# Four one-hot comparisons of a graph-attention tile, given a tile of ones as a second tensor source

## The chip, the cores and the metric

One core of one Trainium2 chip runs the whole program in one launch. The metric is the device time of an execution in microseconds (us). TensorE (PE, with PEld for its weight loads), VectorE (DVE), ScalarE (ACT), GpSimd (POOL) and SyncE (SP) each run their own instruction stream and meet at semaphores.

## The reference, cut to what matters

Four graph networks run one after the other over a graph of 3125 nodes and 103125 edges (sorted by target), each followed by a residual add and a layer norm:

```python
x = _layernorm(x + _L0_gnn_ref(x, edge_index, edge_attr_16, ...))      # graph attention
x = _layernorm(x + _L1_gnn_ref(x, src, dst))                           # three propagations
x = _layernorm(x + _L2_gnn_ref(x, edge_attr_64, edge_index, ...))      # three rounds of messages
x = _layernorm(x + _L3_gnn_ref(edge_index, x))                         # three propagations
```

The change lies in the first of them:

```python
attn = a_src_node[src] + a_dst_node[dst] + edge_attr @ W_edge
attn = jnp.where(attn >= 0, attn, 0.2 * attn)
attn_max = jnp.zeros((n, H)).at[dst].max(attn)
attn = jnp.exp(attn - attn_max[dst])
attn_sum = jnp.zeros((n, H)).at[dst].add(attn)
msg = h[src] * (attn / (attn_sum[dst] + 1e-8))[:, :, None]
out = jnp.zeros((n, H, HD)).at[dst].add(msg)
```

In the same pass over the edges the kernel also counts, for every pair of nodes, how many edges join them. That matrix of counts (`adj`) serves the propagations of the second and fourth network as a matrix product. The one-hot tiles of this change are one factor of those counts.

## The kernel before, in words

The edges are cut into 202 tiles of 512 edges: 128 partitions by J = 4 edges. Because the edges are sorted by target, the targets of a tile lie in a window of W = 24 nodes. The attention pass (`attention_phase`) goes over the tiles in a software pipeline written out by hand. `pipeline` gives each engine an ordered list of steps with lags, so that in one turn VectorE handles `build` of tile t, `attend` of tile t-2, `weigh` of tile t-7 and so on. Buffers come in rings of R = 10 or in pairs. The order on an engine is the order of that list, and nothing reorders it.

What a turn does on each engine:

- GpSimd (`gather`, L530): four indirect DMA instructions fetch the source nodes' rows (`s_rows`), one for each j. It waits for the index from ScalarE and for `s_msg` of the tile ten back (`msg_ok`), and otherwise runs ahead of the others by up to the ring.
- VectorE, in this order: `add_counts` (L576), `exponent` (L605), `mask_maxima` (L600), `attend` (L562, L565, L567; L562 waits for the gathered rows), `merge` (L589), `take_maxima` (L596), `reduce` (L580, L582), `weigh` (L610), `build` (L442, L552, L555) and `add` (L618). Every ten tiles, ahead of `add_counts`, it loads a batch of window bases into registers (L90).
- `build` makes, for each j, the tile `s_ohkey` of 128 x 600 float16. Column c of an edge's row is 1 where c equals that edge's key (window offset times 25 plus source block), and 0 elsewhere. The input `iota_key` is a float16 tile with 0 to 599, and the key is a float32 value per partition. These four instructions a tile are what the change edits.
- TensorE (`count`, L694) multiplies `s_ohsrc` by `s_ohkey`, in two halves of 300 columns, into `ps_counts`, which `add_counts` adds to `adj`. Its first work of a turn that waits for VectorE's last is `scatter` (L735), which waits for `add` (L618).
- ScalarE makes the source one-hots (`s_away` L643, `s_ohsrc` L648), copies transposed tiles out of PSUM, and does the exponentials.

`s_ohkey` is a pair of buffers: `build` of tile t writes over the tile that `count` of t-2 has read, which `add_counts` in the same turn has waited for.

Of the kernel before, what the change touches and what calls it, by code (L numbers as in the profile page):

```python
# [4 lines left out]
F32, BF16, F16, I32 = mybir.dt.float32, mybir.dt.bfloat16, mybir.dt.float16, mybir.dt.int32  # L5
F8 = mybir.dt.float8e4
ALU = mybir.AluOpType
ACT = mybir.ActivationFunctionType
AX = mybir.AxisListType
P = 128  # L10
J = 4
CH = P * J
W = 24
# [426 lines left out]
def one_hot(dve, S, G, out, t):  # L440

    return dve.tensor_tensor(out, G.rel[:, bass.ds(t, 1), :].rearrange("p o j -> p (o j)").unsqueeze(2).broadcast_to([P, J, W]),  # L442
                             G.window[:, :].unsqueeze(1).broadcast_to([P, J, W]), ALU.is_equal)
# [19 lines left out]
def attention_phase(nc, S, G, table0, tableA, edge_attr_16):  # L463
# [5 lines left out]
    with ExitStack() as ctx:  # L469
        sb = lambda name, shape, dt: ctx.enter_context(nc.sbuf_tensor(name, shape, dt))  # L470
# [21 lines left out]
        away = pair(lambda q: sb(f"s_away{q}", [P, J, P], F16))  # L492
        ohsrc = pair(lambda q: sb(f"s_ohsrc{q}", [P, J, P], F16))
        ohkey = pair(lambda q: [sb(f"s_ohkey{q}_{j}", [P, S.NB * W], F16) for j in range(J)])
        key, tmp, valid = (sb(n, [P, S.T, J], F32) for n in ("s_key", "s_tmp", "s_valid"))

        ps_t, ps_s, ps_m, ps_x, ps_e, ps_w = (pb("ps_" + n) for n in ("turned", "scores", "masked", "maxima", "spread", "sums"))
# [8 lines left out]
        with nc.Block() as block:  # L506
# [28 lines left out]
            def _(dve):  # L535

                link = Chain(dve, vch)
                for a in msg[0:2]:
                    link(dve.memset(a[:, :, C0:C0 + 1], 1.0))
                link(dve.tensor_scalar(key[:, :, :], G.rel[:, :, :], G.window[:, 0:1], None, ALU.subtract))  # L540
# [8 lines left out]
                def build(t, q, i):  # L549
                    one_hot(dve, S, G, oh[q][:, :, :], t).then_inc(oh_ok, 1)  # L550
                    dve.wait_ge(win_in[q], 16 * (i + 1))
                    dve.tensor_tensor(winbd[q][:, :, :], win[q][:, :].unsqueeze(1).broadcast_to([JW, J, H]),  # L552
                                      G.blockmask[0:JW, :, :].broadcast_to([JW, J, H]), ALU.mult).then_inc(winbd_ok, 1)
                    for j in range(J):
                        ins = dve.tensor_scalar(ohkey[q][j][:, :], G.iota_key[:, :], key[:, bass.ds(t, 1), j], None, ALU.is_equal)  # L555
                    ins.then_inc(key_ok, 1)

                def attend(t, q, i):
# [55 lines left out]
                def add(t, q, i):  # L614
# [9 lines left out]

                pipeline(dve, S.T, [(2, add_counts), (7, exponent), (6, mask_maxima), (2, attend), (4, merge), (5, take_maxima),
                                    (3, reduce), (7, weigh), (0, build), (8, add)], R, windows)
                next_window(dve, G, moved_on)

# [918 lines left out]
def gnn_program(nc, x, src, dst, edge_attr_16, edge_attr_64, W_node, W_edge, attn_src, attn_dst, ln_gamma, ln_beta,  # L1547
# [12 lines left out]
    with ExitStack() as ctx:  # L1560
# [46 lines left out]
        with ExitStack() as edge_ctx:  # L1607
# [3 lines left out]
            with ExitStack() as first:  # L1611
                fsb = lambda name, shape, dt: first.enter_context(nc.sbuf_tensor(name, shape, dt))
                G.iota_key, G.maxima = fsb("iota_key", [P, S.NB * W], F16), fsb("maxima", [H, S.NP], F32)
                G.src_r, G.src_b, G.src_neg = (fsb(n, [P, S.T, J], F32) for n in ("src_r", "src_b", "src_neg"))
                setup_phase(nc, S, G, x, src, dst, copies)
                attention_weights_phase(nc, S, G)
                project_phase(nc, S, G, "0", G.w0[0:D + 1, :], D + 2 * H, [(0, C0, table0), (C0, C0 + H, tableA)])
                passes = nc.values_load(G.control[0:1, 0:1], min_val=1, max_val=S.NW)
                sweeps = nc.values_load(G.control[0:1, 1:2], min_val=1, max_val=2)
                first_window_phase(nc, S, G, "M", [G.maxima[:, :]])  # L1620
                with nc.Fori(0, sweeps):

                    first_window_phase(nc, S, G, "S", [G.acc[:, :], G.adj[:, :, :]])
                    with nc.Fori(0, passes):
                        attention_phase(nc, S, G, table0, tableA, edge_attr_16)
# [94 lines left out]
```

## Time and profile before

| | us |
|---|---|
| runs | 5223.1 median of 3 (5210.79 to 5223.27) |
| profiled execution | 5225.47 |
| its span | 5223.7 |
| busy PE | 3951.0 (76%) |
| busy POOL | 3344.2 (64%) |
| busy DVE | 2119.8 (41%) |
| busy ACT | 1508.2 (29%) |

The busy times are averages over stages of very different nature. The attention pass is about the first quarter of the span: its first gather starts at 122.8 us, and its last 1363.7 us into the span. The rest (message rounds and propagations) holds no instruction that the change touches. So the numbers to read are those of the window between about 120 and 1370 us.

### The profile page before, as it was taken

What the parts mean: (1) busy time and instruction counts of PE and PEld (TensorE: products, weight loads), DVE (VectorE), ACT (ScalarE), POOL (GpSimd) and SP (SyncE); (2) the same over time, 40 slices, a digit from 0 to 9 for tenths busy, and PEclk for the clock granted to TensorE, in tenths of its full rate; (3) what the DMA queues carried; (4) which work ended last, traced back from release to release, by engine and by line L of the source; (5) the groups of instructions that cost most, each with busy time, mean ns of one, the idle gap of its engine ahead of it and who ended that gap; (6) DMA issues with size and microseconds to landing.
All of it is one profiled execution on the core that took longest, in us unless ns stands there. A gap on an engine that the chain in (4) does not pass through costs nothing. (4 is left out here: it accounts for less than half of the span.)

```text
span 5223.7 us, 95405 instructions
## 1 busy us (share of the span) xinstructions
PE 3951.0 (76%) x24092; PEld 3319.3 (64%) x24092; DVE 2119.8 (41%) x7628; ACT 1508.2 (29%) x5434; POOL 3344.2 (64%) x3357
## 2 busy tenths in 40 slices
PE   2888888888595555555566777777768888888888
PEld 1777777777494444444445666666657777777778
DVE  5777777777753111111122222222232222222285
ACT  0444444444321111111112333333312222222251
POOL 1887888888303777777736777777627777777400
PEclk9655655555596555555557777877855555555589
DMA  1111111111001222222214333333322222222100
GB/s 26 31 29 29 29 29 29 29 29 29 18 2 32 53 53 53 52 53 52 53 28 115 109 109 108 110 108 108 98 67 82 82 82 83 81 82 83 45 2 8
DMA packets 357980, 300.31 MB, mean 57 GB/s; under 512 B 192767, under 2 KB 305643, under 8 KB 357757
## 3 DMA queue, kind: packets, MB, share of 16 engines
q0 software_dynamic: 103424, 160.72, 12.5%
q1 hardware_dynamic: 251298, 136.66, 9.4%
q8 instruction: 65, 1.06, 0.1%
q14 instruction: 159, 1.29, 0.1%
q10 hardware_dynamic: 3034, 0.56, 0.1%
HBM read 259.63 MB, written 38.03 MB: 57 GB/s over the span
## 5 line engine op out<-in xcount | busy, mean ns | idle before, releaser
L530 POOL DMA_INDIRECT s_rows<-table,s_index x808 | 996.0, 1233 | 246.9 <-issue 238.3
L694 PE MATMUL ps_counts<-s_ohkey,s_ohsrc 128*128 128x300 f16 x1616 | 400.6, 422 | 84.8 <-issue 82.7
L694 PEld LDWEIGHTS ps_counts<-s_ohkey,s_ohsrc 128*128 128x128 f16 x1616 | 211.8, 140 | 197.9 <-issue 86.9
L643 ACT ACTIVATE s_away<-iota_p,src_neg 128x128 f16<-128x128 f16 x808 | 257.7, 389 | 0.7
L555 DVE TENSOR_SCALAR s_ohkey<-iota_key,s_key 128x600 f16<-128x600 f16 x808 | 248.3, 368 | 0.0
L735 PEld LDWEIGHTS ps_sums<-s_oh,s_msg 128*69 128x69 f32 x1616 | 197.7, 212 | 35.8 <-DVE acc L618 26.5
L654 ACT COPY s_ohT<-ps_turned 96x128 f32<-96x128 f32 x202 | 52.7, 261 | 540.4 <-PE ps_turned L685 540.4
L735 PE MATMUL ps_sums<-s_oh,s_msg 128*69 128x24 f32 x1616 | 195.5, 269 | 15.3 <-DVE acc L618 15.3
L1012 PE MATMUL ps_p<-parts,adj 128*128 128x192 bf16 (+1 forms) x1875 | 168.3, 251 | 42.7 <-DVE parts L1090 41.1
L576 DVE TENSOR_TENSOR adj<-adj,ps_counts 128x600 f32 x202 | 155.7, 771 | 92.4 <-issue 90.3
L1012 PEld LDWEIGHTS ps_p<-parts,adj 128*128 128x128 fp8e4 x1875 | 162.0, 138 | 49.1 <-issue 40.9
L712 PE MATMUL ps_masked<-ident,s_masked 128*96 128x128 f32 x808 | 188.7, 378 | 0.0
L1309 POOL DMA_INDIRECT e_rows0C<-table_c,e_index0C x136 | 131.7, 968 | 71.9 <-issue 39.3
L1012 PE MATMUL ps_p<-adj,adjT 128*128 128x192 bf16 (+1 forms) x1875 | 166.1, 249 | 4.0 <-DVE adj L1090 3.1
L1012 PEld LDWEIGHTS ps_p<-adj,adjT 128*128 128x128 fp8e4 x1875 | 159.5, 98 | 10.6 <-DVE adj L1090 6.9
L1309 POOL DMA_INDIRECT e_rows1C<-table_c,e_index1C x136 | 132.3, 973 | 41.4 <-issue 39.6
L1309 POOL DMA_INDIRECT e_rows3C<-table_c,e_index3C x136 | 132.2, 972 | 41.4 <-issue 41.1
L1309 POOL DMA_INDIRECT e_rows2C<-table_c,e_index2C x136 | 132.1, 971 | 41.5 <-issue 41.5
L1309 POOL DMA_INDIRECT e_rows0B<-src_table,e_index0B x136 | 130.0, 956 | 41.9 <-issue 39.9
L1309 POOL DMA_INDIRECT e_rows3B<-src_table,e_index3B x136 | 129.7, 954 | 41.4 <-issue 41.1
L1309 POOL DMA_INDIRECT e_rows1B<-src_table,e_index1B x136 | 129.6, 953 | 41.5 <-issue 40.2
L1309 POOL DMA_INDIRECT e_rows2B<-src_table,e_index2B x136 | 129.3, 951 | 41.5 <-issue 40.2
(708 smaller groups left out, 11632.2 us busy)
## 6 DMA issues: line engine op xcount, KB each, us to landing
s_rows<-table,s_index POOLq DMA_INDIRECT x808, 2.4
s_ea<-in_edge_attr_dram SPq DMA_DIRECT2D x201, 32.0 KB
e_ea0A<-in_edge_attr_dram SPq DMA_DIRECT2D x34, 128.0 KB
e_ea1A<-in_edge_attr_dram SPq DMA_DIRECT2D x34, 128.0 KB
e_ea2A<-in_edge_attr_dram SPq DMA_DIRECT2D x34, 128.0 KB
e_ea0B<-in_edge_attr_dram SPq DMA_DIRECT2D x34, 128.0 KB
e_ea1B<-in_edge_attr_dram SPq DMA_DIRECT2D x34, 128.0 KB
e_ea2B<-in_edge_attr_dram SPq DMA_DIRECT2D x34, 128.0 KB
```

Source lines behind the costliest of these rows:

```text
L530: pool.indirect_dma_start(rows[q][:, j, :], None, table0, bass.IndirectOffsetOnAxis(ap=index[q][:, j:j + 1], axis=0)).then_inc(rows_in[q], 16)
L555: ins = dve.tensor_scalar(ohkey[q][j][:, :], G.iota_key[:, :], key[:, bass.ds(t, 1), j], None, ALU.is_equal)
L576: dve.tensor_tensor(window, window, counts, ALU.add).then_inc(adj_ok, 1)
L643: ins = act.activation(away[q][:, j, :], G.iota_p[:, :], ACT.Abs, bias=G.src_neg[:, bass.ds(t, 1), j])
L654: act.copy(ohT[q][:, :], ps_t[0:JW, 0:P]).then_inc(evac, 1)
L694: ins = pe.matmul(ps_a[:, 512 * k:512 * k + HALF], ohsrc[q][:, j, :], ohkey[q][j][:, k * HALF:(k + 1) * HALF], start=(j == 0), stop=(j == ...
L712: ins = pe.transpose(ps_m[0:H * W, j * P:(j + 1) * P], masked[q][:, j, :, :].rearrange("p h w -> p (h w)"), G.ident[:, :])
L735: ins = pe.matmul(ps_w[0:C0 + 1, 0:W], msg[q][:, j, :], oh[q][:, j, :], start=(j == 0), stop=(j == J - 1))
L1012: ins = pe.matmul(ps[n % NPS][:, 0:n_cols], weights[:, b, m * P:(m + 1) * P], parts[(k - 1) % 2][:, b, 0:n_cols], start=(b == 0), stop=(b ...
L1309: pool.indirect_dma_start(rows[q][:, j, :], None, table, bass.IndirectOffsetOnAxis(ap=index[q][:, j:j + 1], axis=0)).then_inc(rows_in[q], 16)
```

## The change

A tile of ones, `s_ones_key`, of the shape and type of `iota_key`, is set once before the pipeline starts. Each of the four comparisons with one tensor input (`tensor_scalar`, key equal to column) becomes `scalar_tensor_tensor` with two: it compares, and multiplies the outcome by the ones. The values written are the same.

```diff
+        ones_key = sb("s_ones_key", [P, S.NB * W], F16)
...
+                link(dve.memset(ones_key[:, :], 1.0))
...
                     for j in range(J):
-                        ins = dve.tensor_scalar(ohkey[q][j][:, :], G.iota_key[:, :], key[:, bass.ds(t, 1), j], None, ALU.is_equal)
+                        ins = dve.scalar_tensor_tensor(ohkey[q][j][:, :], G.iota_key[:, :], key[:, bass.ds(t, 1), j], ones_key[:, :],
+                                                       ALU.is_equal, ALU.mult)
                     ins.then_inc(key_ok, 1)
```

On VectorE, ahead of the pipeline, the order before is:

```order
-L539 MEMSET s_msg 128x4 x2
-L540 TENSOR_SCALAR s_key<-rel,window 128x808
```

and now:

```order
+L539 MEMSET s_ones_key 128x600
+L541 MEMSET s_msg 128x4 x2
+L542 TENSOR_SCALAR s_key<-rel,window 128x808
```

One instruction is added there; the lines below it move by two or three.

In `build` of a tile, on VectorE, the order before is (`s_ohkey_0` to `s_ohkey_3` are the four tiles, `s_ones_key` is the new tile):

```order
L552 TENSOR_TENSOR s_winbd<-s_win,blockmask 96x16
L555 TENSOR_SCALAR s_ohkey_0<-iota_key,s_key 128x600
L555 TENSOR_SCALAR s_ohkey_1<-iota_key,s_key 128x600
L555 TENSOR_SCALAR s_ohkey_2<-iota_key,s_key 128x600
L555 TENSOR_SCALAR s_ohkey_3<-iota_key,s_key 128x600
```

and now:

```order
L554 TENSOR_TENSOR s_winbd<-s_win,blockmask 96x16
L557 SCALAR_TENSOR_TENSOR s_ohkey_0<-iota_key,s_key,s_ones_key 128x600
L557 SCALAR_TENSOR_TENSOR s_ohkey_1<-iota_key,s_key,s_ones_key 128x600
L557 SCALAR_TENSOR_TENSOR s_ohkey_2<-iota_key,s_key,s_ones_key 128x600
L557 SCALAR_TENSOR_TENSOR s_ohkey_3<-iota_key,s_key,s_ones_key 128x600
```

No instruction has moved; four of each tile are of another kind, and waits and semaphores are as they were.

## Rows read from the trace of the kernel before

**Rows 1.** Windows: stretch and its length, busy time by engine, granted clock.
```profile
200.00:400.00 200.00, 177.50 (x1028) 146.31 (x1027) 152.23 (x588) 87.87 (x320) 160.63 (x130) 0.59 0.15 29
800.00:1000.00 200.00, 175.72 (x1046) 145.25 (x1047) 151.93 (x588) 88.65 (x324) 160.66 (x130) 0.60 0.15 29
```

**Rows 2.** Lines, 0 to 1400 us: group, count, busy us, mean ns, idle before.
```profile
L530 POOL DMA_INDIRECT s_rows<-table,s_index x808 | 996.0, 1233 | 246.9 <-issue 238.3 <-ACT s_index L635 5.8 <-DVE s_msg L610 2.7
```

**Rows 3.** Sources L530 and L555: duration min/median/max in ns, first and last start.
```profile
L530 POOL DMA_INDIRECT s_rows<-table,s_index x808: 940/944/2712, 122.8 to 1363.7; - x162
L555 DVE TENSOR_SCALAR s_ohkey<-iota_key,s_key x808: 356/366/507, 129.6 to 1358.5; 128x600 f16<-128x600 f16 x162
```

**Rows 4.** Waits, 120 to 1370 us: total us, times, longest.
```profile
DVE s_score L562 <- DMA s_rows<-table,s_index: 150.5, 118, 2.2
DVE adj L576 <- issue: 90.3, 19, 6.7
DVE s_mrep L596 <- DVE maxima L589: 32.2, 194, 0.2
...
PEld ps_sums L735 <- DVE acc L618: 26.0, 40, 0.7
```

**Rows 5.** Timeline around 700 us: start, length (us), instruction, [idle before].
```profile
705.72 2.26 POOL L530 DMA_INDIRECT s_rows<-table,s_index  x1 [0.30 <-issue]
705.86 0.16 DVE L552 TENSOR_TENSOR s_winbd<-s_win,blockmask 96x16 f32<-96x16 f32 x1
705.94 1.22 DVE L555 TENSOR_SCALAR s_ohkey<-iota_key,s_key 128x600 f16<-128x600 f16 x4
...
707.09 0.17 DVE L618 TENSOR_TENSOR acc<-acc,ps_sums 69x24 f32 x1
...
708.29 0.94 POOL L530 DMA_INDIRECT s_rows<-table,s_index  x1 [0.31 <-issue]
...
709.43 0.17 DVE L562 TENSOR_TENSOR s_score<-ps_scores,s_rows 128x16 f32<-128x16 f32 x1 [1.33 <-DMA s_rows<-table,s_index]
709.54 0.95 POOL L530 DMA_INDIRECT s_rows<-table,s_index  x1 [0.30 <-issue]
...
709.85 0.56 DVE L567 TENSOR_TENSOR s_masked<-s_rows,s_oh 128x384 f32<-128x384 f32 x1
...
710.33 0.16 DVE L589 TENSOR_TENSOR maxima<-maxima,ps_maxima 4x24 f32 x1
```

**Rows 6.** Timeline of VectorE at a batch of register loads and after it.
```profile
732.04 0.17 DVE L618 TENSOR_TENSOR acc<-acc,ps_sums 69x24 f32 x1
738.85 0.78 DVE L576 TENSOR_TENSOR adj<-adj,ps_counts 128x600 f32 x1 [6.63 <-issue]
...
742.56 1.22 DVE L555 TENSOR_SCALAR s_ohkey<-iota_key,s_key 128x600 f16<-128x600 f16 x4
...
747.41 1.22 DVE L555 TENSOR_SCALAR s_ohkey<-iota_key,s_key 128x600 f16<-128x600 f16 x4
...
752.27 1.22 DVE L555 TENSOR_SCALAR s_ohkey<-iota_key,s_key 128x600 f16<-128x600 f16 x4
```

**Rows 7.** Sources of other VectorE operations: min/median/max ns, first and last start.
```profile
L565 DVE SCALAR_TENSOR_TENSOR s_rows<-s_score x202: 174/175/181, 134.4 to 1367.2; 128x16 f32<-128x16 f32 x101
L1100 DVE SCALAR_TENSOR_TENSOR y<-feat,y x75: 224/224/226, 1439.4 to 1598.3; 128x64 f32<-128x64 f32 x75
L1070 DVE SCALAR_TENSOR_TENSOR feat<-agg,scale,feat x50: 284/285/289, 1495.1 to 1598.0; 128x64 f32<-128x64 f32 x50
L567 DVE TENSOR_TENSOR s_masked<-s_rows,s_oh x202: 557/558/624, 134.6 to 1367.4; 128x384 f32<-128x384 f32 x101
L798 DVE TENSOR_TENSOR centred<-y,mean x3: 1824/1824/1826, 1608.1 to 5208.3; 128x1600 f32<-128x1600 f32 x3
```

**Rows 8.** Line of the large fill before the pass, 0 to 1400 us.
```profile
L327 DVE MEMSET adj<- 128x20000 uint32 x1 | 16.7, 16725 | 4.1 <-issue 4.1
L327 DVE MEMSET maxima<- 4x3200 f32 x1 | 2.7, 2725 | 0.6 <-issue 0.6
```

## The prediction

> **What bounds the kernel now.** I read the windows first, because busy shares over the whole span mix stages. In the attention pass POOL is busy 160.6 of every 200 us, PE 175.7 to 177.5, DVE about 152, ACT 88 [rows 1]. No engine is full by busy time, and PE looks fullest. The line of the gathers corrects this: 808 POOL instructions have 996.0 us busy and 238.3 us of idle time put down to issue, 0.30 us ahead of nearly each [rows 2]. Four instructions a tile with these gaps, (996.0 + 246.9) / 202, make 6.15 us. The pass makes a tile every (1358.5 - 129.6) / 201 = 6.11 us, from the first and last start of the comparisons [rows 3]. So POOL runs back to back and sets the pace. The waits say the same from the other side: DVE's largest wait is for gathered rows, 150.5 us in 118 times, while POOL waits for others only 5.8 + 2.7 us [rows 2, 4]. PE is late for nobody.
>
> Why does a gather take 1233 ns in the mean when its median is 944 and its minimum 940 [rows 2, 3]? The timeline shows which are long: one started at 705.72 takes 2.26 us, and the block of four comparisons runs from 705.94 to 707.16 beside it; the next, at 708.29, is back at 0.94 [rows 5]. The excess is 4 x (1233 - 944) = 1.16 us a tile, about the 1.15 us for which the block keeps the engine (705.94 to the start of the next instruction, 707.09). A gather makes no progress while the comparisons run. One at 709.54 takes 0.95 us although L567, an operation with two tensors in SBUF, runs beside it from 709.85 to 710.41 [rows 5]. So one-source comparisons hold the gather up, and an operation with two sources does not.
>
> The Trainium skill ("SBUF — State Buffer", section "SBUF: two separate sides") says that VectorE and GpSimd share a pair of ports, locked for a whole instruction by a VectorE operation in a two-port mode, and by one with two SBUF inputs only against a GpSimd operation that reads SBUF. The first half agrees with 2.26 us beside the block; whether a gather counts as such a reader is a rival below.
>
> **The slack on DVE.** A turn after a batch of register loads has no wait for rows: block to block takes 747.41 - 742.56 = 4.85 us, and again 4.86 [rows 6]. A batch adds 90.3 / 19 = 4.75 us once in ten tiles, 0.45 a tile over the 202 [rows 4]. By the sum over the pass, 6.11 - 150.5 / 202 (0.745) = 5.37 us is what DVE needs per tile with no wait for rows; 4.86 + 0.45 = 5.31 agrees. So DVE has 0.74 us of slack a tile.
>
> **The change part by part.**
>
> *The four comparisons.* The trace has no `scalar_tensor_tensor` on float16 and none of 600 columns. What it has [rows 7]: with a constant, 16 columns take 175 ns and 64 take 224, which is 1.02 ns a column; with a value per partition, as here, 64 columns take 285. Long operations with two sources have the same slope: 384 columns 558, 1600 columns 1824, so (1824 - 558) / 1216 = 1.041 ns. At one column in 1.041 ns the new one takes 285 + 536 x 1.041 = 843 ns, against a median of 366 [rows 3]. Instructions overlap at their ends. Four of 366 ns span 1.22 us, so one starts every (1220 - 366) / 3 = 285 ns, 81 before the last one's end; L567 (558 ns, next start 0.48 us later) gives 78 [rows 5]. I take 843 - 81 = 762 ns from start to start. The block then keeps DVE for 3.05 us, not 1.14: +1.91 us a tile, +385 us over 202 tiles.
>
> Bounds: from below, two float16 columns a cycle, 762 - 312 = 450 ns (half the slope over 600 columns), which gives +0.66 us a tile, +133 us; the outermost end is no change from 285 ns, +0. From above, half the slope's rate, 762 + 625 = 1387 ns, +4.41 us a tile, +890 us. I take 762, because every row with this operation or with two SBUF tensors runs at the full 1.04 ns, and none of them runs faster.
>
> The Trainium skill speaks for both ends. "Vector Engine (DVE) Microarchitecture Reference", section "Points that are easy to get wrong", says that scalar-tensor-tensor with two SBUF sources that are not bfloat16 runs at half throughput; the 1.02 ns a column of rows 7 are float32 and show no halving, so the trace disagrees there, and by the rule the sum would be 5964. "VectorE: DVE Perf Modes", section "What auto-detection actually checks", says that the engine takes two 16-bit elements a cycle if every tensor is 16-bit with unit step, capped by what is enabled for the operation; no row here shows such an operation with two sources, and by that rule the sum would be 5206.
>
> *The gathers.* With two sources I expect the block no longer to stop them: 944 + 305 ns (246.9 us over 808 is 305) is 1.249 us, 5.00 a tile in place of 6.15. POOL then leads DVE until it is stopped by `msg_ok` ten tiles back, and the rows are there when L562 asks. Freed POOL time of 1.15 us a tile is worth nothing, since DVE takes over as the bound.
>
> *What DVE loses in waits.* It absorbs all its waiting for rows first: -150.5 us. New pace: 5.37 + 1.91 = 7.28 us a tile. What is queued behind the block is `add` (L618), for which PE's `scatter` waits (26.0 us already) [rows 4], so PE starts each turn later by the same amount and then idles. PE's work is 177.5 / 200 x 6.11 = 5.42 us a tile at a granted clock of 0.59 [rows 1]; at the lower level, 1.2 GHz (0.50), it would be 6.4 at most, still under 7.28. ACT needs 2.7. Neither ends a turn. The 32.2 us of waits inside DVE and the 90.3 us of register loads stay; they lie in the 5.37.
>
> *The fill of ones.* 600 columns once, on DVE's path before the first build. 20000 columns take 16.7 us and 3200 take 2.7 [rows 8], so at 0.84 to 0.85 ns each it is 0.5 us, and 0.6 with its wait.
>
> *Other stages.* Nothing in them changes.
>
> **The sum.** 5225.5 (the profiled execution's own time, span 5223.7) + 385 - 150.5 + 0.6 = 5461. That execution stood 2.4 us above the median of the runs, so against 5223.1 I forecast 5458 us, 4.5% slower.
>
> **The rivals.**
>
> *A, two columns a cycle (the side of not slower).* Each comparison starts 450 ns after the last, and the gathers are no longer held. DVE needs 5.37 + 0.66 = 6.03 us, POOL 5.00. The pass ends when DVE does: +133 - 150.5 = -17 us, 5206. It decides when the added time on DVE is less than the slack, which is when a comparison starts less than 285 + 745 / 4 = 471 ns after the last. For it: source, ones and output are all float16 and dense, and the old comparisons were quicker than one column in 1.04 ns (366 ns for 600). Against it: none of the scalar-tensor-tensor rows is quicker than that slope, but they are float32, so this stays open.
>
> *B, the block still stops the gathers.* If the new operations hold what a gather needs for their whole length, POOL needs 5.00 + 3.05 = 8.05 us a tile, above DVE's 7.28, and the pass takes (8.05 - 6.11) x 202 = +392 us: 5615. For it: this is what the old block does. Against it: gathers beside L567 keep 0.94 us, and L567 itself, 557/558/624 ns, is hardly ever delayed [rows 3, 5, 7].
>
> *C, half rate.* DVE at 5.37 + 4.41 = 9.78 us a tile, +890 - 150.5 + 0.6 = +740 us: 5964. Against it: the slopes of rows 7.
>
> *D, the cost is hidden.* If slack on DVE were much larger than 0.74 us, for instance because batches of register loads run under the longer block, the time would rise less. At most the block's added 1.91 us could hide in each of 19 batches, -36 us: 5422. The batch stands behind the block and `add` [rows 6], so some of this is possible.
>
> **How the numbers follow.** Forecast, with a little of D in it: 0.82, its own range 5420 to 5490 (754 or 770 ns a comparison is 7 us either way; D gives the low end, a turn with a new wait of 0.15 us on PE the high end). A 0.06, B 0.07, C 0.02, something I don't see 0.03. The range runs from 5418 to 5616, to take in B; A and C stay out. A difference under 0.3% (16 us) could not be told from no change. Slower holds the forecast, B, C and most of the rest: 0.92. A lies at -0.33%, on the border: faster 0.05, same 0.03.
>
> **What would show it.** In the profile of the changed kernel: the comparisons' median, 843 ns (530 says A, about 1470 says C). The gathers' mean back at 944 to 960 ns (near 1.7 us says B). DVE's wait for gathered rows near 0 in place of 150.5, and POOL waiting for `s_msg` or the index in place of issue gaps. DVE about 90% busy in the pass, from 76%; PE's wait for L618 up from 26 us to over 200. First to last comparison 201 x 7.28 = 1463 us. The forecast is wrong if the comparisons are not near 843 ns, or if they are and DVE still waits for rows.

## The result, and the profile after

The changed kernel takes 5588.7 us (median of 4 runs, 5581.34 to 5592.35) against 5216.9 us before: a ratio of 1.0712, 95% interval 1.0695 to 1.0728. It is 372 us slower. The forecast was 5458, or 235 us slower. The time lies in the stated range only because that range was stretched to take in rival B (5615); the forecast's own range, 5420 to 5490, is missed by 99 us. The profiled execution took 5581.34 us, its span is 5579.6.

The windows of the attention pass (stretch, its length, busy PE, PEld, DVE, ACT and POOL with counts, granted clock, DMA share, GB/s) answer to [rows 1]:

```profile
200.00:400.00 200.00, 157.29 (x785) 123.27 (x784) 161.46 (x443) 67.55 (x242) 169.83 (x100) 1.00 0.14 22
800.00:1000.00 200.00, 159.34 (x798) 124.69 (x797) 162.85 (x448) 69.24 (x247) 169.83 (x100) 1.00 0.14 22
```

POOL has gone up from 160.6 to 169.8 us of 200, and DVE from 152 to 162 only, though its work has grown. DVE at 81% is not the full engine that the forecast had (90%). The lines and sources of the two groups that matter (count, busy us, mean ns, idle before; then min/median/max ns, first and last start) answer to [rows 2, 3]:

```profile
L531 POOL DMA_INDIRECT s_rows<-table,s_index x808 | 1361.8, 1685 | 246.9 <-issue 233.2 <-ACT s_index L638 10.4 <-DVE s_msg L613 3.4
L557 DVE SCALAR_TENSOR_TENSOR s_ohkey<-iota_key,s_key,s_ones_key x808: 825/831/836, 131.7 to 1725.2; 128x600 f16<-128x600 f16 x162
```

A comparison takes 831 ns, close to the 843 of the forecast. The gathers, expected back at 944 to 960 ns, have gone from 1233 to 1685 ns in the mean. Four of them with their gaps of 0.306 us make 4 x (1.685 + 0.306) = 7.96 us a tile. The pass makes a tile every (1725.2 - 131.7) / 201 = 7.93 us. So POOL still sets the pace, now 1.81 us a tile later. From the first to the last comparison that is 364.6 us, against 355.9 between the two profiled spans: the loss lies in this pass.

The waits (total us, times, longest) answer to [rows 4]:

```profile
PEld ps_sums L738 <- DVE acc L621: 263.5, 176, 2.0
...
DVE s_score L565 <- DMA s_rows<-table,s_index: 173.8, 117, 3.0
...
DVE adj L579 <- issue: 55.4, 18, 4.9
```

DVE's wait for gathered rows was to vanish and has grown from 150.5 to 173.8 us. The register loads ahead of L579 cost 55.4 us in place of 90.3. PE's wait for the last step of DVE's turn rose from 26 to 263.5 us, as the forecast had it.

The timeline (start, length in us) of one turn answers to [rows 5]:

```profile
706.63 0.41 DVE L613 TENSOR_TENSOR s_msg<-s_rows,s_msg 128x256 f32<-128x256 f32 x1
706.97 0.25 DVE L442 TENSOR_TENSOR s_oh<-rel,window 128x96 f32<-128x96 f32 x1
706.98 4.15 POOL L531 DMA_INDIRECT s_rows<-table,s_index  x1 [0.30 <-issue]
707.13 0.16 DVE L554 TENSOR_TENSOR s_winbd<-s_win,blockmask 96x16 f32<-96x16 f32 x1
707.22 3.09 DVE L557 SCALAR_TENSOR_TENSOR s_ohkey<-iota_key,s_key,s_ones_key 128x600 f16<-128x600 f16 x4
710.24 0.17 DVE L621 TENSOR_TENSOR acc<-acc,ps_sums 69x24 f32 x1
...
711.44 0.94 POOL L531 DMA_INDIRECT s_rows<-table,s_index  x1 [0.31 <-issue]
```

One gather takes 4.15 us. It ends at 711.13, 0.82 us after the block of comparisons (710.31). An undisturbed gather takes 0.94, so this one had done about 0.12 us of work when it was stopped (at 707.10, while L442 ran), and did the other 0.82 when the block was over. The comparisons with two tensor sources stop it until the block ends, as those with one source did.

### The profile page after: what moved, and what is told of

It is laid out like the page before. It is cut to its first block and busy times, and to the rows that moved or that the text cites. A ratio compares the mean times of both kernels' runs of the same rounds, so it can differ in the third digit from the quotient of the medians.

```text
span 5579.6 us, 95406 instructions
## 1 busy us (share of the span) xinstructions
PE 4147.4 (74%) x24092; PEld 3424.1 (61%) x24092; DVE 2502.7 (45%) x7629; ACT 1515.3 (27%) x5434; POOL 3700.4 (66%) x3357
## 5 line engine op out<-in xcount | busy, mean ns | idle before, releaser
L531 POOL DMA_INDIRECT s_rows<-table,s_index x808 | 1361.8, 1685 | 246.9 <-issue 233.2
L557 DVE SCALAR_TENSOR_TENSOR s_ohkey<-iota_key,s_key,s_ones_key 128x600 f16<-128x600 f16 x808 | 624.9, 831 | 0.0
L697 PE MATMUL ps_counts<-s_ohkey,s_ohsrc 128*128 128x300 f16 x1616 | 438.5, 452 | 59.5 <-issue 48.8
L738 PE MATMUL ps_sums<-s_oh,s_msg 128*69 128x24 f32 x1616 | 227.3, 292 | 212.5 <-DVE acc L621 212.5
L697 PEld LDWEIGHTS ps_counts<-s_ohkey,s_ohsrc 128*128 128x128 f16 x1616 | 226.6, 150 | 184.8 <-issue 61.2
L715 PE MATMUL ps_masked<-ident,s_masked 128*96 128x128 f32 x808 | 219.7, 428 | 0.0
L579 DVE TENSOR_TENSOR adj<-adj,ps_counts 128x600 f32 x202 | 155.5, 770 | 55.6 <-issue 55.4
```

The source lines that it names most:

```text
L531: pool.indirect_dma_start(rows[q][:, j, :], None, table0, bass.IndirectOffsetOnAxis(ap=index[q][:, j:j + 1], axis=0)).then_inc(rows_in[q], 16)
L557: ins = dve.scalar_tensor_tensor(ohkey[q][j][:, :], G.iota_key[:, :], key[:, bass.ds(t, 1), j], ones_key[:, :], ALU.is_equal, ALU.mult)
L579: dve.tensor_tensor(window, window, counts, ALU.add).then_inc(adj_ok, 1)
L697: ins = pe.matmul(ps_a[:, 512 * k:512 * k + HALF], ohsrc[q][:, j, :], ohkey[q][j][:, k * HALF:(k + 1) * HALF], start=(j == 0), stop=(j == ...
L715: ins = pe.transpose(ps_m[0:H * W, j * P:(j + 1) * P], masked[q][:, j, :, :].rearrange("p h w -> p (h w)"), G.ident[:, :])
L738: ins = pe.matmul(ps_w[0:C0 + 1, 0:W], msg[q][:, j, :], oh[q][:, j, :], start=(j == 0), stop=(j == J - 1))
```

## The experiments

Theory 1, formed from this trace: a gather needs something early in its life, about 0.12 us after its start, that a VectorE operation with two tensor inputs in SBUF holds, like the old one-source comparison. If the gather asks during a run of such operations that follow each other without a gap, it waits for the run's end. Theory 2, its rival: any long gapless stretch of VectorE does that, wherever the inputs lie. Both explain the result.

Each ratio below is against the kernel before, run beside that experiment: 5226.7 us beside e1 to e4, 5214.8 us beside e5 to e8.

**One column of ones, in SBUF and in PSUM.** The two kernels differ only in where the second source lies. To free a PSUM bank, the outputs of scores and of spread share one in both, with two waits more.

```diff
# e1_column_sbuf, against the changed kernel
+        ones_key = sb("s_ones_key", [P, 1], F32)
...
-                        ... key[:, bass.ds(t, 1), j], ones_key[:, :],
+                        ... key[:, bass.ds(t, 1), j], ones_key[:, 0:1].broadcast_to([P, S.NB * W]),
...
+                    dve.wait_ge(scored, min(t + 6, S.T) if isinstance(t, int) else t + 6)     # exponent
...
+                    pe.wait_ge(score_ok, min(t + 5, S.T) if isinstance(t, int) else t + 5)    # spread_maxima
# e2_column_psum, against e1_column_sbuf
-        ones_key = sb("s_ones_key", [P, 1], F32)
+        ps_ones = pb("ps_ones")
+        ones_key = ps_ones[:, 0:1]
...
```

> The changed kernel with the tile of ones replaced by one float32 column of ones in SBUF that is read again for each of the 600 columns; the outputs of scores and of spread share one PSUM bank, with the two waits that this needs (so that its twin has a bank free). Theory 1 (an operation with two tensor inputs in SBUF holds a gather, and a gather that asks in a run of such operations waits for the run's end): comparisons 831 ns, gathers 1.69 us in the mean, about 5589 us, 10 us either way for the shared bank. Theory 2 (any long, gapless stretch of VectorE holds the gathers, wherever the inputs are): the same 5589. It is the control of the next run. If the stepping over a whole tile mattered, gathers would fall to 1.0 us and the time to about 5460.

> As the run before it, but the column of ones lies in PSUM: the same operation, with one tensor input in SBUF. The comparisons should take 831 ns or up to 60 more. Theory 1: a gather is no longer held by the block, only by the 0.7 us of operations with two SBUF inputs ahead of it; gathers 0.95 to 1.1 us in the mean, VectorE's wait for gathered rows below 20 us, 5450 to 5510 us (VectorE alone at 7.25 to 7.5 us a tile). Theory 2: gathers stay at 1.69 us and the time at about 5589 us, like its control.

Measured: 5636.4 us in SBUF (ratio 1.0789, 1.0771 to 1.0807) and 5401.3 us in PSUM (1.0337, 1.0319 to 1.0354). Sources and lines of the twin in SBUF:

```profile
L557 DVE SCALAR_TENSOR_TENSOR s_ohkey<-iota_key,s_key,s_ones_key x808: 828/832/839, 129.3 to 1769.7; 128x600 f16<-128x600 f16 x162
L531 POOL DMA_INDIRECT s_rows<-table,s_index x808: 942/947/4572, 122.3 to 1775.4; - x162
L531 POOL DMA_INDIRECT s_rows<-table,s_index x808 | 1408.1, 1743 | 247.0 <-issue 238.7 <-DVE s_msg L614 4.3 <-ACT s_index L639 4.0
```

and of the twin in PSUM:

```profile
L558 DVE SCALAR_TENSOR_TENSOR s_ohkey<-iota_key,s_key,ps_ones x808: 824/828/834, 130.2 to 1538.5; 128x600 f16<-128x600 f16 x162
L532 POOL DMA_INDIRECT s_rows<-table,s_index x808: 938/944/1500, 123.3 to 1520.1; - x162
L532 POOL DMA_INDIRECT s_rows<-table,s_index x808 | 804.5, 996 | 594.3 <-DVE s_msg L615 251.4 <-issue 201.3 <-ACT s_index L640 141.5
```

The operation costs VectorE the same (832 and 828 ns), but with its second source in PSUM the longest gather is 1.50 us in place of 4.57, the mean 996 ns in place of 1743, and POOL waits 251.4 us for `s_msg`: it runs ahead. Theory 2 falls. The time is below the 5450 to 5510 us that were expected, because VectorE needs less for a tile than was assumed (below). A second finding is in the PSUM twin's longer gathers:

```profile
656.25 0.56 DVE L571 TENSOR_TENSOR s_masked<-s_rows,s_oh 128x384 f32<-128x384 f32 x1
656.30 1.32 POOL L532 DMA_INDIRECT s_rows<-table,s_index  x1 [0.30 <-issue]
```

L571 is L567 of the kernel before, the operation from which the prediction read that two sources do no harm. This gather started 0.05 us after it, ended at 657.62, and 657.62 - 0.82 = 656.80 is where L571 ends. So L571 does hold a gather that asks while it runs. The one in [rows 5] began 0.31 us before it and had its access behind it.

The PSUM twin is also the kernel that the forecast had in mind: comparisons of 762 ns from start to start with free gathers. It makes a tile every (1538.5 - 130.2) / 201 = 7.01 us where the forecast said 7.28.

The twin in SBUF is 48 us slower than the changed kernel (40 by the two ratios), outside the 10 us that were allowed for the shared bank. Its gathers average 1743 ns in place of 1685, and 4 x 58 ns over 202 tiles make 47 us of it; 200 gathers took over 2 us, against 187. Why is open. The bank, the waits and the repeated column weren't separated.

**Half the dose.** Two of the four comparisons get the ones.

```diff
# e5_two_of_four, against the changed kernel
+                        if j < 2:
                             ins = dve.scalar_tensor_tensor(ohkey[q][j][:, :], ...
+                        else:
+                            ins = dve.tensor_scalar(ohkey[q][j][:, :], G.iota_key[:, :], key[:, bass.ds(t, 1), j], None, ALU.is_equal)
```

> Two of the four comparisons with the tile of ones, two as before, in one block. The block lasts 2 x 0.755 + 2 x 0.285 = 2.08 us. Theory 1 (a gather waits for the end of the run): excess of the gathers 2.05 us a tile, POOL 7.05 us, VectorE only 6.3, so POOL bounds: gathers 1.46 us in the mean and 5400 to 5425 us, half of the whole change. If VectorE's added time were the cause by itself: 5225 - 150 + 190 = 5265 us.

Measured: 5408.4 us (1.0368, 1.0351 to 1.0386). Lines and source:

```profile
L531 POOL DMA_INDIRECT s_rows<-table,s_index x808 | 1185.1, 1467 | 246.9 <-issue 234.4 <-ACT s_index L641 7.1 <-DVE s_msg L616 5.5
L558 DVE SCALAR_TENSOR_TENSOR s_ohkey<-iota_key,s_key,s_ones_key x404: 828/833/839, 131.2 to 1547.4; 128x600 f16<-128x600 f16 x135
```

A tile takes (1547.4 - 131.2) / 201 = 7.05 us, and the time lies in the expected range, 5400 to 5425. Half of the change costs about half of the loss, through the gathers: 1467 ns against 1.46 us expected.

**The comparisons spread over the turn.** Same instructions, no longer side by side, for two sources (e3) and for one (e4).

```diff
# e3_spread_two_source against the changed kernel, e4_spread_one_source against the kernel before
...
+                def compare(j):
+                    def step(t, q, i):
+                        ins = dve....(ohkey[q][j][:, :], ...)
+                        if j == J - 1:
+                            ins.then_inc(key_ok, 1)
+                    return step
...
-                pipeline(dve, S.T, [(2, add_counts), (7, exponent), (6, mask_maxima), (2, attend), (4, merge), (5, take_maxima),
-                                    (3, reduce), (7, weigh), (0, build), (8, add)], R, windows)
+                pipeline(dve, S.T, [(2, add_counts), (0, compare(0)), (7, exponent), (6, mask_maxima), (0, compare(1)), (2, attend), (4, merge),
+                                    (5, take_maxima), (0, compare(2)), (3, reduce), (7, weigh), (0, build), (8, add), (0, compare(3))], R, windows)
```

> The changed kernel with its four comparisons spread over VectorE's turn: after the addition of counts, after the masked maxima, after the taking of maxima and after the addition of messages, each with an operation on PSUM behind it. Same instructions, same sizes. Theory 1: a run now lasts one comparison, so a gather is held 0.76 us at most, about 0.2 in the mean; POOL needs 5.9 us a tile or less, VectorE bounds at 7.25, 5450 to 5480 us. Rival (each comparison costs the gathers its whole length wherever it stands): POOL 7.96 us a tile, gathers 1.69 us, about 5589 us.

> The kernel before (one-source comparisons of 366 ns) with its four comparisons spread over VectorE's turn in the same way. Theory 1: a gather is held 0.29 us at most by one of them, gathers 1.0 to 1.05 us in the mean in place of 1.23, POOL at 5.2 to 5.4 us a tile, VectorE at 5.37 bounds: 5070 to 5120 us, below the kernel before. Rival (the whole length of a comparison is lost wherever it stands): gathers 1.23 us, 5217 us as before.

Measured: e3 5452.5 us (1.0436, 1.0419 to 1.0453), in the expected range, and e4 5131.5 us (0.9818, 0.9802 to 0.9835), 11 us above its range. The rival, by which a comparison costs the gathers its whole length wherever it stands, had no change from 5589 and 5217. The gathers of e3, then of e4:

```profile
L531 POOL DMA_INDIRECT s_rows<-table,s_index x808 | 992.2, 1228 | 456.0 <-DVE s_msg L617 240.1 <-issue 208.8 <-DVE s_masked L574 5.5
```

```profile
L530 POOL DMA_INDIRECT s_rows<-table,s_index x808 | 812.1, 1005 | 321.3 <-issue 220.5 <-DVE s_msg L614 93.2 <-ACT s_index L639 7.3
```

With VectorE's four comparisons at 832 ns as before, e3 is 136 us faster than the changed kernel (144 by the two ratios) through their order alone. Its gathers (1228 ns) were longer than expected (about 0.2 us over 944). One place of e3's timeline shows a reason:

```profile
600.13 0.83 DVE L559 SCALAR_TENSOR_TENSOR s_ohkey<-iota_key,s_key,s_ones_key 128x600 f16<-128x600 f16 x1
600.64 2.06 POOL L531 DMA_INDIRECT s_rows<-table,s_index  x1 [0.30 <-issue]
600.88 0.17 DVE L612 TENSOR_TENSOR s_arg<-ps_spread,s_rows 128x16 f32<-128x16 f32 x1
600.97 0.16 DVE L607 TENSOR_TENSOR s_mbd<-ps_maxima,blockmask 96x16 f32<-96x16 f32 x1
601.05 0.83 DVE L559 SCALAR_TENSOR_TENSOR s_ohkey<-iota_key,s_key,s_ones_key 128x600 f16<-128x600 f16 x1
```

This gather ends at 602.70; less 0.82, it was let in at 601.88, the end of the second comparison. It was not let in at 600.96, when the first ended, though only two short operations on PSUM stood between. They part the comparisons by 0.09 us, and that did not break the run. It is not always so: of 172 gathers that asked during the first comparison (0.12 us after their start), 39 were let in at its end and 133 at the end of the second. What decides is open.

**A gap between the comparisons.** Three waits a tile more, in the changed kernel (e7) and in the kernel before (e8).

```diff
# e7_gaps_two_source against the changed kernel, e8_gaps_one_source against the kernel before
...
                     for j in range(J):
                         ins = dve....(ohkey[q][j][:, :], ...)
+                        if j < J - 1:
+                            ins.then_inc(compared, 1)
+                            dve.wait_ge(compared, 3 * t + (j + 1))
```

> The changed kernel, in which each comparison of a block waits for the one before it to end (three semaphore waits more a tile, nothing else). Operations that wait for the one before start 0.04 us after its end instead of 0.08 us before it, so VectorE gets 0.36 us a tile more. Theory 1 with the run broken by such a gap: a gather slips in behind the comparison that it met, gathers 1.1 to 1.3 us in the mean, VectorE bounds at 7.4 us a tile, 5480 to 5510 us, faster than the changed kernel although it waits more. Rival (a gap this short does not let a gather in): POOL 7.96 + 0.36 = 8.3 us a tile, about 5660 us.

> The kernel before with the same three waits between its one-source comparisons. Theory 1: gathers about 1.05 us, VectorE bounds at 5.7 us a tile, 5140 to 5170 us. Rival (the gap is too short): POOL 6.15 + 0.36 = 6.5 us a tile, about 5295 us.

Measured: e7 5581.8 us (1.0703, 1.0685 to 1.0721), e8 5233.6 us (1.0037, 1.0024 to 1.0050). Both times lie between what theory 1 and its rival gave and in neither range, so they decide nothing; the traces do. Lines, waits and timeline of e7:

```profile
L531 POOL DMA_INDIRECT s_rows<-table,s_index x808 | 882.1, 1092 | 698.3 <-DVE s_msg L616 259.1 <-ACT s_index L641 237.4 <-issue 201.8
...
DVE adj L582 <- issue: 101.5, 20, 7.4
...
700.93 0.83 DVE L557 SCALAR_TENSOR_TENSOR s_ohkey<-iota_key,s_key,s_ones_key 128x600 f16<-128x600 f16 x1
701.66 0.94 POOL L531 DMA_INDIRECT s_rows<-table,s_index  x1 [2.31 <-ACT s_index L641]
701.92 0.84 DVE L557 SCALAR_TENSOR_TENSOR s_ohkey<-iota_key,s_key,s_ones_key 128x600 f16<-128x600 f16 x1 [0.15 <-DVE s_ohkey L557]
```

The gathers fall to 1092 ns and POOL waits for others, so the gaps let them in: the one at 701.66 asks in the gap behind 701.76 and is not held. All 229 gathers that asked during a comparison were let in at the end of that one; in the changed kernel, 78 of the 79 that asked during the first were let in at the end of the fourth. But a wait costs VectorE more than was assumed. Comparisons start 0.99 us apart (700.93, 701.92) where they started 0.755 apart, so three waits cost 0.71 us a tile, not 0.36. And the cost of the register loads is back at 101.5 us from 55.4. Added to the 7.01 us of the PSUM twin, 0.71 and (101.5 - 55.4) / 202 = 0.23 make 7.95, and VectorE makes a tile in (1724.2 - 131.1) / 201 = 7.93 us. It is chance that this is also what POOL needed in the changed kernel. The price of a wait could have been read before: in [rows 4], L596 waits 32.2 us in 194 times for the operation ahead of it, 0.17 each. The same holds for e8:

```profile
L530 POOL DMA_INDIRECT s_rows<-table,s_index x808 | 842.7, 1043 | 396.7 <-issue 233.3 <-DVE s_msg L613 124.2 <-ACT s_index L638 38.9
L555 DVE TENSOR_SCALAR s_ohkey<-iota_key,s_key x808: 363/376/588, 130.9 to 1376.4; 128x600 f16<-128x600 f16 x162
...
DVE adj L579 <- issue: 115.6, 39, 7.9
```

Its gathers are short too (expected 1.05 us), but a tile takes (1376.4 - 130.9) / 201 = 6.20 us and not 5.7: three waits at about 0.24 are 0.72, and the register loads 115.6 us where they were 90.3. A wait that adds 0.24 us to an operation is no cheap remedy; another order is.

**The better version.** Two comparisons at the end of the turn, behind the one-hots of the tile, and the addition of messages ahead of them (one-source comparisons).

```diff
# e6_spread_build_last, against e4_spread_one_source
-                                    (5, take_maxima), (0, compare(2)), (3, reduce), (7, weigh), (0, build), (8, add), (0, compare(3))], R, windows)
+                                    (5, take_maxima), (3, reduce), (7, weigh), (8, add), (0, build), (0, compare(2)), (0, compare(3))], R, windows)
```

> The kernel before with one-source comparisons spread, in another order: after the addition of counts, after the masked maxima, and the last two behind the one-hots of the tile at the end of the turn, with the addition of messages ahead of them. The register loads then stand behind 0.8 us of work that waits for nothing. Gathers about 1.0 us, waits put down to issue before the addition of counts 85 us in place of 101.7, 5110 to 5135 us. If the longer run at the end of a turn holds the gathers again, they go to 1.1 us and the time to 5150.

Measured: 5096.4 us (0.9769, 0.9752 to 0.9785), 118 us faster than the kernel before, and below the 5110 to 5135 us expected. Lines, source and waits:

```profile
L530 POOL DMA_INDIRECT s_rows<-table,s_index x808 | 829.3, 1026 | 281.8 <-issue 219.9 <-ACT s_index L639 34.9 <-DVE s_msg L614 25.5
L557 DVE TENSOR_SCALAR s_ohkey<-iota_key,s_key x808: 354/366/605, 131.0 to 1242.7; 128x600 f16<-128x600 f16 x162
...
DVE adj L580 <- issue: 97.9, 21, 7.2
```

A tile takes (1242.7 - 131.0) / 201 = 5.53 us, from 6.11. The gathers are slightly longer than in e4 (1026 against 1005 ns), but the comparisons are delayed less by them: 378 ns in the mean against 399, which is 17 us over the pass. Between the two passes lie 26 us. The register loads hardly changed (97.9 against 101.7 us), so the reason given for this order in the expectation accounts for 4 of them.

## Why the prediction was right or wrong

Direction and range held; what was said of the gathers did not. By its own last test (comparisons near 843 ns, and VectorE still waiting for rows) the forecast is wrong, and that the range held is owed to rival B inside it, which had a chance of 0.07.

**What bounds the kernel before: right.** POOL's gathers set the pace. e4 and e6 show it from the side of a gain: VectorE does the same work, less of the gathers' time is lost, and the time falls by 95 and 118 us.

**The price of a comparison: right.** Forecast 843 ns and 762 from start to start; measured 831 and (3.09 - 0.831) / 3 = 0.753. The rates of rivals A and C, twice and half this one, are both excluded by 831 ns. The Trainium skill's half rate for scalar-tensor-tensor with two sources that are not bfloat16 ("Vector Engine (DVE) Microarchitecture Reference", section "Points that are easy to get wrong") does not hold here: float16 with 831 ns for 600 columns runs at the full rate of [rows 7]. Nor did the Trainium skill's two elements a cycle for 16-bit tensors ("VectorE: DVE Perf Modes", section "What auto-detection actually checks") come into play for this operation.

**"An operation with two sources does not hold the gather up": wrong, and this is the step that failed.** The prediction had 5.00 us a tile for POOL; it is 7.96. With it fell the -150.5 us for VectorE's waits: they are 173.8. The step rested on one gather in [rows 5], beside which L567 ran. That gather had started 0.31 us before L567 and so had its access behind it. The trace of the kernel before held the evidence, in other turns:

```profile
148.54 0.56 DVE L567 TENSOR_TENSOR s_masked<-s_rows,s_oh 128x384 f32<-128x384 f32 x1
148.83 1.08 POOL L530 DMA_INDIRECT s_rows<-table,s_index  x1 [0.30 <-issue]
...
373.31 2.70 POOL L530 DMA_INDIRECT s_rows<-table,s_index  x1 [0.30 <-issue]
373.38 0.42 DVE L610 TENSOR_TENSOR s_msg<-s_rows,s_msg 128x256 f32<-128x256 f32 x1
373.72 0.25 DVE L442 TENSOR_TENSOR s_oh<-rel,window 128x96 f32<-128x96 f32 x1
373.89 0.17 DVE L552 TENSOR_TENSOR s_winbd<-s_win,blockmask 96x16 f32<-96x16 f32 x1
373.97 1.23 DVE L555 TENSOR_SCALAR s_ohkey<-iota_key,s_key 128x600 f16<-128x600 f16 x4
...
393.36 0.94 POOL L530 DMA_INDIRECT s_rows<-table,s_index  x1 [0.30 <-issue]
393.38 1.34 DVE L555 TENSOR_SCALAR s_ohkey<-iota_key,s_key 128x600 f16<-128x600 f16 x4
```

The gather at 148.83 asks while L567 runs and is held until 149.09, where L567 ends. The gather at 373.31 asks at about 373.43, when L610 has begun and the comparisons have not. L610, L442 and L552 have two inputs in SBUF, and it is held through them and the block, until 373.31 + 2.70 - 0.82 = 375.19. The one at 393.36 got in first: it keeps its 0.94 us, and the block takes 1.34 in place of 1.22. So the one that is first holds the other up, in both directions. By the second half of the Trainium skill's rule ("SBUF — State Buffer", section "SBUF: two separate sides"), two SBUF inputs count against a GpSimd operation which reads SBUF; the traces agree, if a gather is such a reader, of its index tile, for a short time near its start. That it is the index read is inferred from the rule; no run here changed that read alone. By the same rule of the Trainium skill the lock lasts for a whole instruction. That does not fit: VectorE held gathers over up to four comparisons, and the gather of 0.94 us held VectorE up by 0.12.

**Rival B: right in mechanism, 0.07 was too little.** It said 8.05 us a tile and 5615 us; the trace has 7.93 and the runs 5588.7. The difference is 0.12 us a tile, 24 us: not every turn loses a whole block, as 16 gathers were let in between two comparisons (a turn at 715 us of the changed kernel had 1.48 us as its longest).

**What DVE would need: 0.27 us a tile too high.** The forecast, had its gathers been free, would still have missed: the twin in PSUM has 7.01 us a tile, not 7.28. Of this, 0.17 is rival D, which was given little weight. The register loads cost 55.4 us where they cost 90.3, because the longer block runs while they are made (with two of the four comparisons changed they cost 74.2); D allowed up to 36 us and 35 came. The other 0.10 is in part the comparison (762 ns taken, 753 measured: 0.04), and the rest wasn't traced.

**PE and ACT off the path: right.** PE's wait for L621 rose as forecast and cost nothing by itself.

## What to carry to other kernels

Whether one engine's operation stops another's is decided at the moment when the other asks. Before a row is taken as evidence that it does not, check that the two overlapped at that moment, and look at the longest instances of the victim (2.70 us here) and not at the median. Where VectorE and gathers issued by GpSimd run side by side, try an order with operations on PSUM between those with two SBUF inputs or one-source fast ones: the order alone was worth 136 us with the slower comparisons and 118 us with the faster ones. Two short operations between are not always enough (133 of 172 gathers were held on).

## What the runs showed of the hardware that was not expected

The granted clock of the pass differs widely between kernels with the same matmuls: 0.59 before, 1.00 after [rows 1 and the windows above], 0.50 in the PSUM twin. Of the two levels, 1.2 and 2.4 GHz, 0.50 is the lower and 1.00 the higher, yet the count matmuls followed each other as slowly in one as in the other. Here are a window of the PSUM twin, then one group of eight matmuls in the changed kernel and one in the PSUM twin:

```profile
200.00:400.00 200.00, 181.07 (x911) 141.80 (x910) 183.91 (x513) 80.69 (x288) 111.20 (x113) 0.50 0.15 26
```

```profile
403.03 2.17 PE L697 MATMUL ps_counts<-s_ohkey,s_ohsrc 128*128 128x300 f16 x8
```

```profile
404.42 2.17 PE L699 MATMUL ps_counts<-s_ohkey,s_ohsrc 128*128 128x300 f16 x8
```

The profile models the ends of matmuls, so their starts count: between 200 and 1000 us, the median from one start to the next inside such groups is 0.249 us in both. So the granted clock in the rows did not tell TensorE's speed in this stage. What it stands for there is open; since PE was not the bound in either, it costs nothing here.
